# Routed outputs scattered to a row of their own per token and choice, and summed on chip at the end

### What is the reference?

```python
h = tok(x, W, b)                        # 64 clips x 15 tokens x 192
h = h + attn(layernorm(h))
n = layernorm(h)
t = rmsnorm(n, norm_scale)              # 960 x 192
top_vals, top_idx = top_k(t @ gate_w.T + gate_b, 4)
comb = onehot(top_idx) * softmax(top_vals)
y = expert(t)                           # up (2 x 384), swiglu, down (192), 16 experts
out = h + n + sum_over_experts(comb * y)
```

### What was edited?

A new DRAM tensor `y_rows` has one row for each choice of each token, 4 x 960 rows of 192. The scatters write there, without adding and without waiting for one another. The row number needs the choice as well as the token: the one-hot `lo_hot` now holds 1 to 4 in place of 1, and VectorE takes the choice and the token apart after the matmul. `h` is still stored to `out`, and read back at once in a flat layout, 128 partitions of 1440 numbers. When all 45 scatters have landed, SyncE and ScalarE each load two of the four choices (720 KB each) in the same layout, VectorE adds columns 0 to 959 and GpSimd columns 960 to 1439, one choice after the other, and SyncE stores the sum to `out`.

```diff
+        y_rows = nc.dram_tensor("y_rows", (K * TOKENS, H), F32).ap()
...
+        def load_outputs(engine, k):
+            engine.dma_start(y_flat[k], flat(y_rows[k * TOKENS:(k + 1) * TOKENS, :])).then_inc(s_sum_in[k], 16)
...
             sp.wait_ge(s_base_out, 16)
+            sp.dma_start(h_flat, flat(out_rows)).then_inc(s_flat, 16)
             sp.sem_inc(s_landed, 1)
             for j in range(MT):
                 sp.wait_ge(s_put[j % YS], 16 * (j // YS + 1))
                 sp.sem_inc(s_landed, 1)
+            for k in range(0, K, 2):
+                load_outputs(sp, k)
+            sp.wait_ge(s_sum_dve, K)
+            sp.wait_ge(s_sum_pool, K)
+            sp.dma_start(flat(out_rows), h_flat).then_inc(s_out, 16)
+            sp.wait_ge(s_out, 16)
...
-                g.tensor_scalar(lo_hot[:, c, :], iota_s[:, :], pos_lo[:, c:c + 1], None,
-                                ALU.is_equal).then_inc(s_hot_pool, 1)
+                g.tensor_scalar(lo_hot[:, c, :], iota_s[:, :], pos_lo[:, c:c + 1], float(c % K + 1),
+                                ALU.is_equal, ALU.mult).then_inc(s_hot_pool, 1)
...
                 pool.wait_ge(s_yc, m + 1)
-                pool.wait_ge(s_landed, after[m])
-                g.indirect_dma_start(out=out_rows,
+                g.indirect_dma_start(out=y_rows,
                                      out_offset=bass.IndirectOffsetOnAxis(ap=put_row[:, m:m + 1], axis=0),
-                                     in_=ysb[m % YS], in_offset=None, compute_op=ALU.add,
-                                     bounds_check=TOKENS - 1, oob_is_err=False,
+                                     in_=ysb[m % YS], in_offset=None,
+                                     bounds_check=K * TOKENS - 1, oob_is_err=False,
                                      ).then_inc(s_put[m % YS], 16)
...
+            pool.wait_ge(s_flat, 16)
+            c = slice(BY_VECTOR, FLAT)
+            for k in range(K):
+                pool.wait_ge(s_sum_in[k], 16)
+                if k > 0:
+                    pool.wait_ge(s_sum_pool, k)
+                g.tensor_tensor(h_flat[:, c], h_flat[:, c], y_flat[k][:, c], ALU.add).then_inc(s_sum_pool, 1)
...
+            act.wait_ge(s_landed, MT + 1)
+            for k in range(1, K, 2):
+                load_outputs(act, k)
...
-            d.tensor_copy(get_row[:, :], ps_rows[:, 0:MT]).then_inc(s_table, 1)
-
-            link(d.tensor_scalar(pad_now[:, :], ps_rows[:, MT:2 * MT], -SKIP, SKIP, ALU.mult, ALU.add))
-            d.tensor_tensor(put_row[:, :], pad_now[:, :], ps_rows[:, 0:MT], ALU.add).then_inc(s_table, 1)
+            link(d.tensor_scalar(choice[:, :], ps_rows[:, MT:2 * MT], 1.0, None, ALU.max))
+            link(d.reciprocal(row[:, :], choice[:, :]))
+            link(d.tensor_tensor(row[:, :], row[:, :], ps_rows[:, 0:MT], ALU.mult))
+            d.tensor_scalar(get_row[:, :], row[:, :], 0.25, None, ALU.add).then_inc(s_table, 1)
+
+            d.tensor_scalar(choice[:, :], choice[:, :], -1.0, float(TOKENS), ALU.add, ALU.mult)
+            link(d.tensor_scalar(pad_now[:, :], ps_rows[:, MT:2 * MT], 0.5, SKIP, ALU.is_lt, ALU.mult))
+            dve.wait_ge(s_table, 1)
+            link(d.tensor_tensor(choice[:, :], choice[:, :], get_row[:, :], ALU.add))
+            d.tensor_tensor(put_row[:, :], pad_now[:, :], choice[:, :], ALU.add).then_inc(s_table, 1)
```

More of the change, by code:

```diff
@@ L61 @@
 XTS = 4
-SKIP = 4096.0
+SKIP = 8192.0
+FLAT = TOKENS * H // 128
+BY_VECTOR = 960
 REST = 4
@@ L111, in audio_tower_kernel @@
         xrem_sb = sb("xrem_sb", [GK, TILES // STRIPS, TT])
-        h = sb("h", [TT, TILES, H])
+        h_all = sb("h_all", [128, TILES * H])
+        h = h_all[0:TT, :].rearrange("p (i n) -> p i n", i=TILES)
+        h_flat = h_all[:, 0:FLAT]
         hn_all = sb("hn_all", [128, TILES * H])
@@ L171, in audio_tower_kernel @@
         pad_now = sb("pad_now", [SLOTS, MT])
+        choice = sb("choice", [SLOTS, MT])
+        row = sb("row", [SLOTS, MT])
         get_row = sb("get_row", [SLOTS, MT], U32)
@@ L314, in audio_tower_kernel @@
         s_landed = sem("s_landed")
+        s_flat = sem("s_flat")
+        s_sum_in = [sem(f"s_sum_in{k}") for k in range(K)]
+        s_sum_dve = sem("s_sum_dve")
+        s_sum_pool = sem("s_sum_pool")
+        s_out = sem("s_out")
         s_xT = sem("s_xT")
@@ L340, in audio_tower_kernel, with flat @@
         out_rows = out[0:TOKENS, :]
+        def flat(rows):
+            return rows.rearrange("t n -> (t n)").rearrange("(p n) -> p n", n=FLAT)
+        y_flat = [x_sb[:, k * FLAT:(k + 1) * FLAT] for k in range(K)]
+        def load_outputs(engine, k):
+            engine.dma_start(y_flat[k], flat(y_rows[k * TOKENS:(k + 1) * TOKENS, :])).then_inc(s_sum_in[k], 16)
         block = ctx.enter_context(nc.Block())
@@ L494, in gather @@
                                      ).then_inc(s_got[m % XG], 16)
-            after = {}
             def scatter(m):
[L500 to L504, removed]
                 pool.wait_ge(s_yc, m + 1)
-                pool.wait_ge(s_landed, after[m])
-                g.indirect_dma_start(out=out_rows,
+                g.indirect_dma_start(out=y_rows,
                                      out_offset=bass.IndirectOffsetOnAxis(ap=put_row[:, m:m + 1], axis=0),
-                                     in_=ysb[m % YS], in_offset=None, compute_op=ALU.add,
-                                     bounds_check=TOKENS - 1, oob_is_err=False,
+                                     in_=ysb[m % YS], in_offset=None,
+                                     bounds_check=K * TOKENS - 1, oob_is_err=False,
                                      ).then_inc(s_put[m % YS], 16)
@@ L843, in _ @@
             for c in [c for c in range(PAIRS) if c % POOL_EVERY < POOL_EVERY - 1]:
-                d.tensor_scalar(lo_hot[:, c, :], iota_s[:, :], pos_lo[:, c:c + 1], None,
-                                ALU.is_equal).then_inc(s_hot, 1)
+                d.tensor_scalar(lo_hot[:, c, :], iota_s[:, :], pos_lo[:, c:c + 1], float(c % K + 1),
+                                ALU.is_equal, ALU.mult).then_inc(s_hot, 1)
             dve.wait_ge(s_own, 1)
@@ L900, in _ @@
                 gated(j)
+            dve.wait_ge(s_flat, 16)
+            c = slice(0, BY_VECTOR)
+            for k in range(K):
+                dve.wait_ge(s_sum_in[k], 16)
+                if k > 0:
+                    dve.wait_ge(s_sum_dve, k)
+                d.tensor_tensor(h_flat[:, c], h_flat[:, c], y_flat[k][:, c], ALU.add).then_inc(s_sum_dve, 1)
         @block.tensor
```

### Where does the old version spend its time?

The page is one execution under the profiler, slowest core; times in us unless marked ns, Lnnn a source line. Parts: engine busy times, 40 slices in busy tenths (PEclk is TensorE's granted clock), DMA queues, the critical chain, the costliest instruction groups (busy, mean ns, idle before and its releaser), DMA issues.

```text
span 270.9 us, 6093 instructions
## 1 busy us (share of the span) xinstructions
PE 237.0 (87%) x1950; PEld 219.3 (81%) x1950; DVE 163.9 (61%) x575; ACT 113.2 (42%) x201; POOL 159.9 (59%) x169
## 2 busy tenths in 40 slices
PE   4699999998557899999999999999999999999500
PEld 3498999998444789999999999999999999998300
DVE  1122466667789138777777777777777777777300
ACT  0101222224207703755555555555555666652200
POOL 5011235446579772466887687776767776727382
PEclk9999999999955559999999999999999999999755
DMA  7899999999930146043443344433342443512100
GB/s 257 272 357 256 354 273 348 217 356 232 361 77 9 26 118 173 21 65 64 61 79 62 56 58 75 61 62 54 59 66 43 62 61 59 70 18 29 11 0 0
DMA packets 22984, 33.08 MB, mean 122 GB/s; under 512 B 7234, under 2 KB 15930, under 8 KB 22954
## 3 DMA queue, kind: packets, MB, share of 16 engines
q1 hardware_dynamic: 12654, 21.47, 27.3%
q0 software_dynamic: 8640, 9.24, 21.4%
q10 hardware_dynamic: 1660, 1.98, 2.4%
HBM read 27.93 MB, written 6.21 MB: 126 GB/s over the span
## 4 chain that ended last, share of the span: by engine, by line
PE 74%; DMA 8%; POOL 5%; DVE 4%; ACTq 3%; issue 3%; POOLq 1%; ACT 1%; DVEq 0%
PE bank L1130 25%; PE bank L1154 17%; PE bank L1140 13%; PE bank L924 7%; DMA b_comb<-in_b 6%; PE bank L1115 4%; POOL x_sb L488 3%; PE bank L970 2%; PE bank L962 2%; PE bank L979 1%; POOL out L507 1%; DMA xg_all<-t_rows,get_row 1%; PE bank L1014 1%; POOLq L70 1%; PE bank L996 1%
## 5 line engine op out<-in xcount | busy, mean ns | idle before, releaser
L507 POOL DMA_INDIRECT out<-ln_all,put_row x45 | 72.1, 1603 | 37.6 <-SPq L394 16.0
L1130 PE MATMUL bank<-hn_all,x_sb 128*128 128x128 f32 x540 | 71.0, 282 | 0.4
L1130 PEld LDWEIGHTS bank<-hn_all,x_sb 128*128 128x128 f32 x540 | 66.6, 196 | 4.0 <-issue 3.8
L623 ACT COPY x_sb<-w_sb 128x1158 f32 x45 | 51.8, 1158 | 21.8 <-DVE x_sb L880 18.1
L492 POOL DMA_INDIRECT xg_all<-t_rows,get_row x45 | 45.3, 1006 | 20.4 <-issue 11.3
L1154 PE MATMUL bank<-w_sb,tokw 128*128 x270 | 52.4, 330 | 1.6 <-ACT ln_all L635 1.6
L873 DVE TENSOR_SCALAR x_sb<-bank,x_sb 128x128 f32<-128x128 f32 x135 | 38.9, 343 | 19.5 <-PE bank L1140 19.5
L1154 PEld LDWEIGHTS bank<-w_sb,tokw 128*128 128x128 f32 x270 | 43.4, 192 | 2.4 <-issue 2.2
L629 ACT ACTIVATE x_sb<-x_sb 128x384 f32<-128x384 f32 x45 | 23.5, 523 | 38.4 <-DVE x_sb L873 38.4
L880 DVE TENSOR_SCALAR x_sb<-bank,x_sb 128x128 f32<-128x128 f32 x135 | 38.6, 341 | 0.0
L924 PE MATMUL bank<-tokw,x_sb 128*120 128x192 f32 x176 | 32.8, 343 | 5.2 <-DMA x_sb<-in_x 5.2
(11 more groups left out here) (147 smaller groups left out, 215.5 us busy)
## 6 DMA issues: line engine op xcount, KB each, us to landing
w_sb<-in_w SPq DMA_DIRECT2D x24, 384.0 KB, 13.6
x_sb<-in_x SPq DMA_DIRECT2D x7, 660.0 KB, 11.3
w_sb<-in_w SPq DMA_DIRECT2D x16, 288.0 KB, 13.3
t_rows<-hn_all SPq DMA_DIRECT2D x8, 90.0 KB, 4.5
xg_all<-t_rows,get_row POOLq DMA_INDIRECT x45, 3.1
out<-h SPq DMA_DIRECT2D x1, 720.0 KB, 5.0
out<-ln_all,put_row POOLq DMA_INDIRECT x45, 3.6
tokw<-in_tok_w ACTq DMA_DIRECT2D x1, 480.0 KB, 5.4
```

The costliest lines, as they stand in the source:

```text
L507: g.indirect_dma_start(out=out_rows, out_offset=bass.IndirectOffsetOnAxis(ap=put_row[:, m:m + 1], axis=0), in_=ysb[m % YS], in_offset=None ...
L623: a.copy(stage[j % STAGES], w_sb[:, bass.ds(number[j] * WE, STAGE)]).then_inc(s_stage, 1)
L1130: t.matmul(outs[p][:, m * SLOTS:(m + 1) * SLOTS], w[:, p * I + m * 128:p * I + (m + 1) * 128], xT[j % XTS][:, 0, :], start=(m == 0), stop= ...
```

### How fast was the old version?

| | us |
|---|---|
| median of 3 runs (lowest, highest) | 274.23 (271.49, 278.26) |
| the profiled execution's own time | 272.6 |
| its span in the profile | 270.9 |

### What happened to the run time?

Slower: a run takes 4.9% more time than it did.

The changed kernel takes 286.27 us (median of 10 runs, 284.56 to 287.9); the kernel before, run beside it, 273.89 us. The ratio is 1.049 (95% interval 1.045 to 1.053): slower by 12.4 us between these medians. The ratio leaves out four of the ten runs before, which were more than 1.5% above the fastest; against the median of the other six, 272.96 us, the loss is 13.3 us. The profiled execution took 285.34 us, with a span of 283.6 us in place of 270.9, which is 12.7 us more.

What follows compares the result with a forecast made beforehand. TensorE was taken to set the pace until the last product. A 16.9 us serial tail less 7.4 us saved gave 9.5 net; with 0.8 us for VectorE, 10.3 us on 272.6 to 274.2: about 283.5 us, between 279 and 289.

Steps and rivals of the forecast that it cites:

- a new serial tail of loads, adds and a store: After the last scatter lands: loads, last add, store and issues in series, 16.9 us, or 9.5 us net.
- TensorE sets the pace until the last product, and the change gains nothing there: From about 97 us to the last product: TensorE busy 19.9 of 20 us, so removing GpSimd's waits gains only afterwards.
- Without waits the last scatter goes out right behind the last product, which takes off 7.4 us: At the end: GpSimd keeps up, last scatter issued at about 256.7 us in place of 264.14, 7.4 us less.
- the time of 256.7 us: Forecast issue of the last scatter, where GpSimd in the kernel before was taken to wait last for ScalarE.
- Four loads take 10.2 us at the highest rate seen: After the last landing: 2.95 MB at 361 GB/s take 8.2 us, with some 2 us of latency 10.2 us.
- One add of 1.5 us remains behind the last load: In the tail: only the last choice's add follows the loads, GpSimd's 480 columns taking about 1.5 us.
- The store takes 5.0 us, and then the 3.2 us that always follow: At the end: the 720 KB store takes 5.0 us, as storing `h` did; 3.2 us more end the span.
- a fixed 3.2 us behind the last landing: Kernel before: last scatter lands at 267.7 us, and 3.2 us more pass to the end of the span.
- Three VectorE operations more, 0.8 us, and a second operation in the one-hots for free: Before the first gather: three small VectorE operations add about 0.8 us; the second operation in GpSimd's one-hots adds nothing.
- this price: GpSimd's one-hots: if their second operation were not free, ten of them could cost 2 us.
- a landing put at 3.6 us: Last scatter: lands 3.6 us after its issue, so the outputs have landed at about 260.3 us.

### Why was the prediction right, and where steps of it missed?

The forecast was 283.5 us (279 to 289), slower, by a new serial tail of loads, adds and a store that costs more than the free scatters give back. The time was 286.27 us, and the main cause is that tail: with the loads, the adds and the store left out, the changed kernel took 270.28 us, so they cost 16.0 us, while scatters and table together gain 4.2 us on the 274.45 us of the kernel before.

- **TensorE sets the pace until the last product, and the change gains nothing there.** Right: first gather to last product took 164.5 us before and 164.6 after.
- **Without waits the last scatter goes out right behind the last product, which takes off 7.4 us.** The size was about right: it went out 8.2 us behind the product before and 1.3 after, so 6.9 us were won. The reason was only half right. I gave the gain to the waits for earlier experts; with those waits put back and only the adding left out, the kernel took 286.76 us, no more than the changed one, and its last scatter also went out 1.3 us behind the product. So the order alone makes no backlog; it needs the adding too: 1.60 us of GpSimd for a scatter and 3.6 us to land (median), against 1.02 and 2.4 us without. Whether the adding alone would make one no run shows. And the time of 256.7 us, which I had read as GpSimd's last wait for ScalarE, was a wait for the order: the scatter that starts there is the fifth from the last, ScalarE had scaled its tile 11 us before, and GpSimd was held until SyncE had counted the landing of the scatter ahead of it, at 255.85 us. That it lay near the forecast's time was luck.
- **Four loads take 10.2 us at the highest rate seen.** Close: 9.6 us from the first issue at 261.5 to the last landing at 271.1, with 370 GB/s in the slice that holds most of it. But it is not the last load that the end hung on.
- **One add of 1.5 us remains behind the last load.** This step failed. GpSimd's 480 columns took 1.92 to 2.16 us, four of them 8.4 us, and they ran as one chain from the first landing at 267.5 to 275.9, 4.8 us past the last landing. VectorE was slow at its share too: its first add of 960 columns took 1.16 us, the later ones 1.83 to 1.96, and with GpSimd's adds taken away it needed 1.67 us for 1440, that is 1.16 ns a column in place of up to 2.04. The Trainium skill ("GPSIMD Engine Reference", section "Specifications") says that GpSimd shares its SBUF interfaces with VectorE and that they collide when VectorE's instruction has two SBUF inputs. By that rule adds should be slow only beside the other engine's, and the traces agree, with 1.67 us alone. But not both were slow at once: VectorE's add of 1.16 us ran inside GpSimd's first, which took 2.16. The eight adds end in turn, VectorE's at 268.7, 270.7, 272.8 and 274.9 us and GpSimd's at 269.7, 271.8, 273.9 and 275.9, each 1.0 to 1.1 us behind the other engine's last, as if each waited for the other's to end. So splitting the columns won nothing: the eight took 8.4 us, where VectorE alone took 7.0 for all columns. How fast GpSimd adds alone no run here shows.
- **The store takes 5.0 us, and then the 3.2 us that always follow.** This step failed as well, though its sum of 8.2 us came near the 7.7 us from GpSimd's last add to the end. The store landed in 3.2 us, and the kernel did not end with it. It ended with GpSimd's closing drain, the instruction with which each engine ends its program before it meets the others: it was over 7.4 us after GpSimd's last instruction, 4.2 us later than the store. With all adds given to VectorE the kernel took 280.53 us, 5.7 us less, of which only 1.6 us were the adds; one GpSimd memset of 0.1 us behind VectorE's last add took that kernel to 285.85 us. In the kernel before, too, what I read as a fixed 3.2 us behind the last landing was this drain, which ended 4.9 us behind the end of GpSimd's last scatter instruction.
- **Three VectorE operations more, 0.8 us, and a second operation in the one-hots for free.** The first gather came 0.9 us later for the table, as forecast; the second operation was not free. GpSimd's ten one-hots went from 814 to 941 ns on average and took 1.7 us more from the first's start to the last's end. The prediction named this price and left it out of its sum. With this table part alone put into the kernel before, it took 276.39 us against 274.45.

So the kind of loss was foreseen, a serial tail that costs more than the scatters give back; that the total came within 2.8 us was in part luck. The adds (4.8 us past the last load in place of 1.5) and the one-hots (1.7 in place of 0) were some 5 us short, and a store priced too high (5.0 us for 3.2), a closing priced too low (3.2 for 4.4) and a landing put at 3.6 us, where the last one took 2.7 before and 2.1 after, offset a part of that.

### What carries over to other kernels?

An engine's last instruction has a price of its own: look in the trace for what each engine does between its last instruction and the end of the span, and give work at the end to an engine that closes quickly, here VectorE in place of GpSimd. Before splitting work over two engines, see whether their instructions end in turn, as these adds did. Before taking away an order that a trace shows waits for, ask whether the waits are long because of the order alone or because of the slow operation under it. And work that is moved behind the last producer is paid in full, loads, adds and store, where adding into place had been hidden under TensorE.

### What did the runs show of the hardware?

- GpSimd's closing DRAIN ended 7.4 us after its last instruction in every kernel that scatters without adding (behind a scatter, behind an add, and behind a memset of 0.1 us), and 4.9 us in those that add. In the changed kernel VectorE's ended with its last add, at 274.9 us, and SyncE's took 7 ns. Why the two times differ is open.
- An indirect scatter of 128 rows of 768 bytes that adds kept GpSimd for 1.60 us and landed in 3.6 us (median); without adding 1.02 and 2.4 us. GpSimd's times are means.
- A second arithmetic operation in a GpSimd tensor_scalar of 120 x 128 took it from 814 to 941 ns (means of ten).
- VectorE's adds of two SBUF operands took 1.16 ns a column with GpSimd idle. Beside GpSimd's adds the first took 1.21 and the others 1.9 to 2.04, and the adds of the two engines ended in turn, 1.0 to 1.1 us apart.
